# High parts of four head weights copied in other slots of a two-layer transformer kernel

### Which function is being tuned?

```python
x = x + _L0_attn_ref(_layernorm(x), ...)
x = x + _L0_ffn_ref(_layernorm(x), ...)    # router, 8 experts + 1 shared expert
x = x + _L1_attn_ref(_layernorm(x), ...)   # below
x = x + _L1_ffn_ref(_layernorm(x), ...)

# in _L1_attn_ref, x already normalized
Q = jnp.einsum('btc,ncd->btnd', x, W_Q) + b_Q
K = jnp.einsum('btc,ncd->btnd', x, W_K) + b_K
V = jnp.einsum('btc,ncd->btnd', x, W_V) + b_V
...
z = jnp.einsum('bnqk,bknd->bqnd', probs, V)
out = jnp.einsum('bqnd,ndm->bqm', z, W_O) + b_O
```

### What does the change do?

ScalarE copies the high parts of heads 0 to 3 in slots 31, 32, 42 and 43, behind the silus of the slot, in place of slots 46, 49, 54 and 57. GpSimd's code is the same: it makes each low part when the high part is there.

```diff
 GU_ON_ACT, GU_BEFORE_NORM = 4, 6
 DOWN_SPLIT_AT = SHARED_AT[0] + 3
+HEADS_SPLIT_AT = [DOWN_SPLIT_AT + N_GROUPS, DOWN_SPLIT_AT + N_GROUPS + 1, SHARED_AT[1] + 2, SHARED_AT[1] + 3]
...
                 b_high_hT(act, t - 1, e - 1)
             if (t, e) == TURN_AT:
                 c_high_xT(act, 0)
-            if t >= 2 and e in (E // 2, E - 1):
-                c_high_head(act, 2 * (t - 2) + e // (E - 1))
         if n in DOWN_SLOTS:
             b_high_hT(act, *DOWN_SLOTS[n])
...
             b_scalar_steps(act, n)
             if DOWN_SPLIT_AT <= n < DOWN_SPLIT_AT + N_GROUPS:
                 b_high_down(act, n - DOWN_SPLIT_AT)
+            if n in HEADS_SPLIT_AT:
+                c_high_head(act, HEADS_SPLIT_AT.index(n))
         b_scalar_end(act)
```

### What did one profiled run look like?

How to read it: one execution, slowest core, us unless ns; L and a number is a source line. 1 busy time by engine, 2 the same in 40 slices (tenths; PEclk the granted TensorE clock), 3 DMA queues, 4 the chain that set the end, 5 groups by cost and what they waited for, 6 DMA issues and landing times.

```text
span 406.4 us, 7020 instructions; the slowest of 8 cores (399.8 to 406.4 us)
## 1 busy us (share of the span) xinstructions
PE 338.1 (83%) x2310; PEld 279.7 (69%) x2310; DVE 322.5 (79%) x804; ACT 222.7 (55%) x537; POOL 162.7 (40%) x145
## 2 busy tenths in 40 slices
PE   0417776699999699675889999999999999888996
PEld 0116545577889699554578888868888888675886
DVE  2788986576757746858889999899999988857786
ACT  2437997588325342453466666556665556543652
POOL 4479304034001322245415555544445545420344
PEclk9955996999999899898989999999999999999999
DMA  7999300000000000952202223812112222000001
GB/s 117 218 340 340 110 2 2 0 2 0 2 2 1 2 0 2 297 170 54 52 2 52 53 52 66 246 33 46 46 34 54 54 52 52 2 2 1 0 2 52
DMA packets 11203, 26.54 MB, mean 65 GB/s; under 512 B 2328, under 2 KB 3744, under 8 KB 10784
## 3 DMA queue, kind: packets, MB, share of 16 engines
q1 hardware_dynamic: 11168, 26.10, 23.8%
HBM read 17.71 MB, written 0.52 MB: 45 GB/s over the span
## 4 chain that ended last, share of the span: by engine, by line
PE 53%; DVE 29%; ACT 6%; issue 6%; DMA 4%; SPq 0%; DVEq 0%; ACTq 0%
PE bank L1494 9%; PE bank L1558 6%; PE bank L1586 6%; PE bank L1531 5%; PE bank L1603 5%; PE bank L1097 4%; PE bank L1573 3%; DVE c_probs L1430 3%; PE bank L1125 3%; PE bank L1916 2%; DVE a_nmax L666 2%; DMA c_cross<-c_raw 2%; ACT a_probs L595 2%; DMA xres<-x 1%; PE bank L742 1%
## 5 line engine op out<-in xcount | busy, mean ns | idle before, releaser
L1288 POOL TENSOR_TENSOR c_turn<-c_raw,cosT 128x512 f32<-128x512 f32 (+2 forms) x34 | 47.1, 1387 | 97.9 <-DVE c_qkT L1405 69.3
L1251 POOL TENSOR_TENSOR c_w_lo<-c_w_raw,c_high 128x512 fp32r<-128x512 f32 x32 | 44.9, 1408 | 47.0 <-ACT c_high L1245 47.0
L1430 DVE TENSOR_SCALAR c_probs<-c_probs,c_rsum 128x128 f32<-128x128 f32 (+1 forms) x64 | 53.4, 876 | 0.0
L1318 ACT ACTIVATE c_raw<-bank,c_bias 128x512 f32<-128x512 f32 (+2 forms) x34 | 22.6, 663 | 48.5 <-PE bank L1494 48.5
L1494 PE MATMUL bank<-c_xT,c_high 128*128 128x512 f32 (+2 forms) x144 | 44.1, 391 | 5.1 <-DVE c_v L1412 2.9
L1558 PE MATMUL bank<-c_qkT 128*128 128x256 f32 (+3 forms) x128 | 44.1, 453 | 1.0 <-DVE c_qkT L1405 0.7
L1586 PE MATMUL bank<-c_pT,c_v 128*128 128x512 f32 (+2 forms) x192 | 42.9, 335 | 0.8 <-DVE c_zT L1441 0.5
L1335 ACT ACTIVATE c_probs<-bank,c_nmax 128x256 f32<-128x256 f32 (+1 forms) x64 | 33.3, 523 | 16.5 <-DVE c_nmax L1418 16.2
L595 ACT ACTIVATE a_probs<-bank,a_nmax 128x128 f16<-128x128 f32 (+1 forms) x64 | 33.5, 528 | 12.3 <-DVE a_nmax L666 11.6
L1097 PE MATMUL bank<-b_gu_hi,b_xT 128*128 128x352 f32 x128 | 35.5, 337 | 1.4 <-DVE b_hid L953 1.0
L1435 DVE TENSOR_TENSOR c_pT<-bank,c_pT 128x512 fp32r<-128x512 f32 (+1 forms) x64 | 30.7, 481 | 7.5 <-ACT c_pT L1343 7.3
(11 more groups left out here) (239 smaller groups left out, 911.1 us busy)
## 6 DMA issues: line engine op xcount, KB each, us to landing
c_w_raw<-in_c SPq DMA_DIRECT2D x2, 4096.0 KB, 23.7
c_cross<-c_raw SPq DMA_DIRECT2D x60, 128.0 KB, 2.3
b_gu_raw<-in_b SPq DMA_DIRECT2D x2, 1408.0 KB, 14.0
b_dn_raw<-in_b SPq DMA_DIRECT2D x1, 1664.0 KB, 19.5
d_up_raw<-in_d SPq DMA_DIRECT2D x1, 1024.0 KB, 7.5
d_dn_raw<-in_d SPq DMA_DIRECT2D x1, 1024.0 KB, 10.8
xres<-x SPq DMA_DIRECT2D x1, 512.0 KB, 6.0
out<-xres SPq DMA_DIRECT2D x4, 128.0 KB, 1.9
```

Of the source, the lines that this page charges most:

```text
L1251: pool.tensor_tensor(head_low(h)[:, cols], head_raw(h)[:, cols], head_high(h)[:, cols].bitcast(F32), ALU.subtract).then_inc(w_lo, 1)
L1288: pool.tensor_tensor(turn[:, j, cols], raw[:, h % 2, j, cols], cosT[:, cols], ALU.mult).then_inc((first_cos if first else qk_cos)[j], 1)
L1430: dve.tensor_scalar(pr, pr, c_rsum[:, h % 2, i:i + 1], None, ALU.mult).then_inc(c_probs_ready[i], 1)
```

### How fast was the old version?

| | |
|---|---|
| time, median of 3 runs | 406.6 us (406.14 to 406.68) |
| profiled execution, its own time | 408.2 us |
| span of its slowest core (core 2) | 406.4 us |
| spans of its 8 cores | 399.8 to 406.4 us |
| TensorE busy | 338.1 us, 83% |
| VectorE busy | 322.5 us, 79% |
| ScalarE busy | 222.7 us, 55% |
| GpSimd busy | 162.7 us, 40% |

### What happened to the run time?

Run time went down by 0.52%.

The changed kernel takes 404.95 us (median of 12 runs) against 406.98 us for the kernel before beside it, so 2.0 us less: ratio 0.9948, 95% interval 0.9932 to 0.9965. Of each kernel's twelve executions one ran disturbed, 6% longer; the ratio leaves it out. The profiled execution of the changed kernel took 405.27 us, its slowest core (core 3) a span of 403.5 us; the rows are of that core, as those of the kernel before are of its slowest, core 2.

What follows compares the result with a forecast made beforehand. Between 124 and 139 us VectorE's in-order stream (router, hidden products, layer-norm pieces) was taken as the bound, TensorE waiting for it; -2.7 (layer norm) + 1.5 (router) - 0.3 (clock) = -1.5 us, giving 405.1 us, range 403.0 to 407.0.

Steps and rivals of the forecast that it cites:

- the copies cost ScalarE nothing: ScalarE, slots 31, 32, 42, 43: copies of about 1 us each hardly matter; only slot 43 delays a silu, about 0.3 us.
- the subtractions of heads 0 and 1, moved to about 101 to 107 us, free 2.7 us and harm nothing there: Layer norm's small VectorE operations lose 2.7 us of holds; at 101 to 107 us only PSUM-reading work, expected unhurt, is met.
- 1.5 us of it comes back in the router: Router's mask and weights, beside GpSimd's subtractions of heads 2 and 3 from about 125.8 to 131 us: 1.5 us given back.
- the case in which three router operations each wait: Router: three small operations each wait for a half subtraction; weights up to 2.7 us later, some 0.6 hidden, about 2 returns.
- the case in which one does: Router: only one small operation waits for a half subtraction, and 0.5 us returns.
- the clock brings 0.3 us: TensorE before 139 us: shorter pause may keep its clock; twelve matmuls 2.26 against 1.42 us, 0.3 of that 0.8 counted.
- it passes on in full: Stages behind only start earlier, so the whole sum of -1.5 us reaches the kernel's time.
- The strongest way to the other side: All router operations wait, TensorE stops over 2 us near 128 us, its clock falls for the experts behind: 407.8 us.

### Why was the prediction right in its total, and wrong in two of its terms?

**The main cause.** The change moves GpSimd's subtractions, and with them which small VectorE operations are held up. On the median core 2.8 us of holds in a layer norm went and 2.3 us came back in the router, net about 0.5 us. The other 1.5 us of the 2.0 us is TensorE's clock: with the layer norm free, TensorE's pause ahead of the down matmuls shrank from 3.3 to 0.5 us, and the matmuls behind it ran at the full clock, in 4.34 instead of 5.87 us. Filling that pause in the kernel before with matmuls whose result nobody reads, with nothing else changed, gave 405.77 us against 406.97.

Point by point, with the forecast of 405.1 us against 404.95 us measured:

- **That the copies cost ScalarE nothing: right.** With the copies in their new slots but GpSimd held at its old times, the kernel took 407.07 us against 406.97 (ratio 0.9991 to 1.0024).
- **That the subtractions of heads 0 and 1, moved to about 101 to 107 us, free 2.7 us and harm nothing there: right.** The three layer-norm operations fell from 0.79 + 1.28 + 1.20 us to 0.17 + 0.16 + 0.17 us, 2.77 us in sum. Beside GpSimd at its new place, VectorE's product with a PSUM input takes 0.75 us, as it took 0.76 us before, and the stretch that holds these subtractions, from GpSimd's memset at about 98 us to the router's mask, lasts 28.3 us on the median core before and after. With GpSimd's subtractions only delayed past the layer norm, the stretch from the router's mask to the hidden low part, the low part of the hidden transposes that the down matmuls wait for, shrank from 12.25 to 9.51 us.
- **That 1.5 us of it comes back in the router: mis-sized, it was 2.3 us.** The forecast named the case in which three router operations each wait (about 2 us) and the case in which one does (0.5 us), and took a value between. All three waited on all eight cores: 1.0 to 1.1, 1.2 and 0.8 us each, where 0.17 to 0.18 us is their own length. The weights came 2.55 us later behind the mask, and only about 0.25 us of that was hidden, where the forecast counted on 0.6. It had TensorE waiting for VectorE from 124 us on; on the slowest core of the kernel before, TensorE ran from 124.6 to 135.6 us without a pause, and up to 129.0 us its gate and up matmuls are what the chain that ended last goes through. The late weights made it stop for 2.0 us. With heads 2 and 3 put back at their late slots, 2.3 us of that stretch returned, and the kernel took 402.93 us.
- **That the clock brings 0.3 us: mis-sized, it was 1.5 us.** The forecast counted only the twelve matmuls right behind the pause (2.26 against 1.42 us) and took about a third of their loss. On the slowest core of each profile these twelve fell to 1.68 us. The low clock also covered the next expert's six gate and up matmuls (1.76 us before, 0.96 after) and the four transposes behind them (0.61 and 0.44 us), and on one core still later ones: the stretch took 5.63 to 7.04 us on the eight cores before and 4.33 to 4.35 us after. Nor did the forecast see that the pause would shrink by all that the layer norm got back. The router's hold delays TensorE as well as VectorE, so it leaves the later pause as it is: 0.53 us in the changed kernel, 0.54 us with heads 2 and 3 put back, and 0.56 us with GpSimd only delayed, two kernels in which the router is not held.
- **That it passes on in full: right.** From the router's mask to the mixture's last residual the median core needs 32.24 us in place of 34.24, and the time fell by 2.03 us.
- **The strongest way to the other side, that TensorE stops for over 2 us at the held router, its clock falls for the experts behind and the time is 407.8 us: half came true.** TensorE did stop for 2.0 us, but its clock fell behind that stop on only one core of the eight in the profiled execution, core 0, where the granted clock was 0.80 in the stretch behind it and the hidden low part came 13.32 us after the mask in place of 11.77. The windows of that core after the change, the stop and what follows:

```profile
127.00:129.30 2.30, 0.27 (x2) 0.01 (x1) 2.16 (x6) 0.32 (x1) 2.30 (x3) 1.00 0.01 4
129.30:138.00 8.70, 8.68 (x46) 8.68 (x47) 5.89 (x26) 2.50 (x7) 0.66 (x1) 0.80 0.01 2
```

So the total was near by luck: two errors offset each other, -2.77 + 2.29 - 1.53 = -2.0 us, where the forecast had -2.7 + 1.5 - 0.3 = -1.5 us. Of the 0.5 us left, 0.4 us was made up by the time that it started from, 406.6 us, where the kernel before took 406.98 us beside the change.

Which operations are held agrees with the Trainium skill, "SBUF — State Buffer", section "Who interferes with whom": VectorE has one port pair of its own and one shared with GpSimd. An operation with two SBUF inputs contends with a GpSimd instruction that reads SBUF, and so does one like `tensor_scalar` in a mode that uses both pairs, where whichever was issued first has the shared pair for its whole instruction and the other blocks; an operation with at most one SBUF input outside these modes does not contend. The trace agrees: after the change the mask and the two products are held (1.03, 1.21 and 0.78 us), and the reduction and the reciprocal between them are not (0.17 us each).

That the matmuls slow down behind a pause is in the trace a fall of the granted clock, from 1.00 to 0.62 in the mean of the stretch from 139.0 to 143.5 us of the kernel before. The Trainium skill, "TensorE: Matmul & The Clock Gate", section "What's actually happening", calls the idle state 1.2 GHz and the busy one 2.4 GHz; the trace agrees, the same six matmuls of 352 columns taking 1.76 us in that stretch and 0.96 us after the change, 1.8 times as long.

### What carries over to other kernels?

When a helper engine's work is moved, look for the small VectorE operations beside its new place: a 0.2 us operation on a serial chain can last until the GpSimd instruction that it meets ends, here 0.8 to 1.3 us each, and three in a row cost a stage 2.3 us. The places that cost nothing here were beside VectorE work that reads PSUM: only delaying GpSimd to such a place gave 401.98 us, more than twice the gain of moving the copies. And look at the length of each of TensorE's pauses, not only at their sum: a pause of 3.3 us lowered the clock on all eight cores of the profiled execution and cost another 1.5 us behind it, while in the changed kernel's profiled execution one of 2.0 us lowered it on one core of eight, and one of 0.5 us on none.

### What did the runs show of the hardware?

The same `TENSOR_SCALAR` on one element in each partition is not held beside GpSimd, while on two it is. In the kernel before, at the layer norm of tile 2 (VectorE's timeline, then GpSimd's):

```profile
154.49 0.15 DVE L175 TENSOR_SCALAR ln_var<-ln_mv 128x1 f32<-128x1 f32 x1
```

```profile
152.56 2.53 POOL L1251 TENSOR_TENSOR c_w_lo<-c_w_raw,c_high 128x512 fp32r<-128x512 f32 x2 [2.06 <-ACT c_high L1245]
```

It runs 0.15 us in the middle of a subtraction that lasts until 155.09 us, where the form with two elements, in the layer norm of tiles 0 and 1 of the same kernel, was held to 0.79 us. All eight cores show the same. Nor is one element too short to be held: a product on one element, further on in the same kernel, lasts 0.89 us beside GpSimd where the same operation takes 0.16 us alone (VectorE's timeline, then GpSimd's):

```profile
163.28 0.89 DVE L152 TENSOR_TENSOR ln_sq<-ln_rstd 128x1 f32<-128x1 f32 x1
```

```profile
163.14 1.96 POOL L1288 TENSOR_TENSOR c_turn<-c_raw,cosT 128x384 f32<-128x384 f32 x2 [2.59 <-ACT c_raw L1318]
```

That the one-element `TENSOR_SCALAR` goes free fits the pairing that the Trainium skill, "VectorE: DVE Perf Modes", section "Mode 2×_2P — use both read ports for one tensor", describes, in which the second port starts half-way through the elements; no run here tests this reading further.
